# Two graph-attention and mixture-of-experts layers: scores read from PSUM, token numbers kept in the payload buffers, unread products around TensorE's waits

## The chip, the cores and the metric
The kernel runs on one core of a Trainium2 chip. The metric is the device time of one launch in microseconds; lower is better. All data are float32 in HBM; the products of the experts are done in pairs of float16 parts.

## What is computed
8192 tokens of 128 features (128 graphs of 64 nodes) pass through two layers. Each layer adds a graph attention over its normalised input, and then a mixture of eight experts of which each token uses two. The reference, cut to what matters (`_L0_...` and `_L1_...` differ in weights, masks and in that only layer 0 normalises inside its experts):
```
x = x + gat0(layernorm(x), adj)     # e = leaky_relu(s_src_i + s_dst_j, 0.2)
x = x + moe0(layernorm(x))          # e = where(adj == 0, -1e9, e)
x = x + gat1(layernorm(x), adj)     # alpha = softmax(e); out = alpha @ (x W)
x = x + moe1(layernorm(x))          # layer 1: mask -9e15, relu on the result

logits = x @ Wr + br; top_p, top_idx = top_k(softmax(logits), 2)
y = gelu(x @ W1[e] + b1[e]) @ W2[e] + b2[e]     # for both experts of a token
out = w[0] * y[0] + w[1] * y[1]
```

## The kernel before
Tokens are worked in 8 blocks (`NBLK`) of 1024, each 8 tiles (`TILES`) of 128. Each layer `L` has two stages.

**Routing** (`blocks(L)` on every engine). For each block: layer norm of the input (VectorE `statistics`, ScalarE `norm_input`), transposes on TensorE (`transpose_input`), attention scores and features (`features`; the scores lie in `bank[2]`), masking and maximum on VectorE (`scores`), exponentials on ScalarE, attention products on TensorE, residual sum and second statistics on VectorE (`add_attention`), then the router: `route` finds the two best experts, `ranks` on TensorE counts earlier tokens of the same expert, `places` turns that into row numbers (`slot`). GpSimd then sends the payload `pay` of the block (normalised features in float16 pairs, the token's number in column D, its expert in column D + 1) with 16 indirect scatters of 128 rows into `row_buf` (L456), which so becomes sorted by expert. In layer 1 the block's input is the sum of three loads: x of layer 0 and its two expert results. `arrive` waits for them and multiplies the results by their weights (L969), `take_in` adds them (L977).

The order on VectorE is written out by hand in `step(i, d)` of its `blocks`: take in block n+1, first statistics of n+1 with `route(n-1)` woven between its operations, `low_parts(n-1)`, `add_attention(n)` with `places(n-1)` woven in, `scores(n+1)`, `arrive(n+2)`. Buffers `xin`, `yin`, `pay`, `slot` and `x1w` are double (index q = n mod 2). On ScalarE the order is `attention(n)`, high parts, router exponentials, `norm_input(n+1)`, `input_columns(n+1)`, `copy_scores(n+1)` (L739, the scores from PSUM to `e_sb`), `normalise` of the new x, `copy_features(n+1)`.

`keep_busy(times)` issues products of 512 columns on TensorE whose result nobody reads: 10 and 7 a block in layer 0, 0 and 8 in layer 1, and 112 at the start of layer 1.

**Groups** (`groups(L)`). The sorted rows are worked in 71 groups (`NG`) of 256 rows, each of one expert. Once the routing is done VectorE makes the tables of groups (`group_tables`) and splits the weights of the experts into float16 parts (`split_first`, signal `w_ready`). SyncE waits for the tables, writes padding rows behind each expert's rows (L380), waits for all scatters, and loads groups `AHEAD` = 4 deep (`load_group`: a register load of the row number, then the DMA, L389 and L390). TensorE transposes a group (L614), multiplies up (L628) and down (L642), ScalarE copies (L808) and applies Gelu (L815), VectorE splits the hidden values (`split`, L1201 and L1205), marks rows of padding (`place`), adds the bias (`finish`, L1218), and GpSimd scatters the results (L464) into `y_buf` by token number. Every engine runs the groups in turns of 8. Semaphores order everything; each engine works strictly in its own order.

The token numbers of a block come from `tok_run`, copied into the payload (L1015) and raised by 1024 per block (L1036); between the layers it is set anew (L1247):
```
V.tensor_copy(pay[q][:, :, D], tok_run[:, :])
...
V.tensor_scalar(tok_run[:, :], tok_run[:, :], float(BLK), None, ALU.add)
V.tensor_scalar(pay[q][:, :, D + 1], r1[:, :], -1.0, float(NE), ALU.mult, ALU.add)
```

## Time and profile before
| | us |
|---|---|
| median of 3 runs | 965.69 (958.6 to 968.75) |
| the profiled execution | 966.77 |
| its span, first to last instruction | 964.9 |
| mean granted TensorE clock | 0.832 |
| TensorE busy | 688.7 (71%) |
| VectorE busy | 734.9 (76%) |
| ScalarE busy | 499.7 (52%) |
| GpSimd busy | 556.4 (58%) |

Times in the profile are microseconds from the first instruction. PE is TensorE (PEld its weight loads), DVE VectorE, ACT ScalarE, POOL GpSimd, SP SyncE; a q behind an engine's name is its sequencer. L456 is line 456 of the kernel before. The granted clock is a share of the full clock of 2.4 GHz: 1.00, or 0.50 for 1.2 GHz. In a timeline a row is start, duration, engine, line, operation, out<-in, count, and in brackets the idle time of the engine just before it and what ended it ("issue": nothing that the profile shows).

### The profile page before, as it was taken

The page shows a single profiled execution, that of the slowest core. Times are in us where ns is not written, and L with a number is a line of the kernel's source. Part 1 is how long each engine was busy: PE and PEld are TensorE (multiplying, and loading weights), DVE is VectorE, ACT ScalarE, POOL GpSimd, SP SyncE. Part 2 cuts the span into 40 slices and gives each one's busy share as a digit, 9 for nine tenths or more (in the row PEclk, how much of TensorE's full clock was granted, in tenths as well). Part 3 has the DMA queues.
Part 4 walks back from the last instruction along what each step waited for, and adds up shares of the span by engine and source line. Part 5 has one row for each costly group of instructions (what it writes and reads, how often), then busy time and mean ns, then how long its engine had stood idle before and what let it go on. Part 6 is the DMA issues. An engine that isn't in the chain of part 4 may idle for free.

```text
span 964.9 us, 23945 instructions
## 1 busy us (share of the span) xinstructions
PE 688.7 (71%) x6353; PEld 562.8 (58%) x6384; DVE 734.9 (76%) x2554; ACT 499.7 (52%) x1129; POOL 556.4 (58%) x544
## 2 busy tenths in 40 slices
PE   3877788550999999999977878987305777777600
PEld 2655466450999999998455656776204655566400
DVE  6678988752899999998478888887544788788628
ACT  2556655410777777775146655556304655555334
POOL 0036777775376677767100766666772777777720
PEclk9978977855999999999987777668657999999855
DMA  8373333332233323326432444222232333333757
GB/s 220 110 168 111 104 96 97 91 98 73 67 94 86 87 81 85 88 78 174 142 103 82 132 141 140 86 83 67 69 116 73 103 107 96 96 100 102 234 224 315
DMA packets 129397, 111.45 MB, mean 116 GB/s; under 512 B 30306, under 2 KB 112681, under 8 KB 129352
## 3 DMA queue, kind: packets, MB, share of 16 engines
q1 hardware_dynamic: 112072, 77.04, 28.6%
q0 software_dynamic: 17280, 33.87, 10.7%
q8 instruction: 21, 0.34, 0.2%
q14 instruction: 24, 0.20, 0.1%
HBM read 60.32 MB, written 52.36 MB: 117 GB/s over the span
## 4 chain that ended last, share of the span: by engine, by line
PE 32%; DVE 25%; issue 19%; POOL 12%; ACT 6%; DMA 4%; SPq 1%; POOLq 1%; DVEq 1%; ACTq 0%
PE bank L628 9%; PE bank L642 9%; POOL row_buf L456 6%; POOL y_buf L464 5%; PE bank L519 5%; DVE stat L906 3%; PE bank L516 3%; ACT xn L703 2%; PE bank L500 2%; DMA y_buf<-g_y,g_dst 2%; DVE xin L977 2%; DVE yin L969 2%; DVE x1w L996 2%; PE bank L614 2%; DVE e_msk L956 1%
## 5 line engine op out<-in xcount | busy, mean ns | idle before, releaser
L456 POOL DMA_INDIRECT row_buf<-pay,slot x256 | 264.0, 1031 | 233.4 <-DVE slot L1070 155.2
L464 POOL DMA_INDIRECT y_buf<-g_y,g_dst x284 | 292.2, 1029 | 135.9 <-issue 86.1
L808 ACT ACTIVATE g_xT<-bank 128x512 f16<-128x512 f16 x142 | 84.9, 598 | 167.4 <-PE bank L614 165.2
L628 PE MATMUL bank<-g_xT,w 128*128 128x256 f16 x1278 | 169.0, 279 | 1.7 <-ACT g_xT L808 1.0
L628 PEld LDWEIGHTS bank<-g_xT,w 128*128 x1278 | 118.8, 100 | 20.9 <-issue 2.8
L614 PE MATMUL bank<-ident,g_in 128*128 128x128 f16 x568 | 57.4, 225 | 84.6 <-DMA g_in<-row_buf 73.4
L815 ACT ACTIVATE xn<-bank,b_cols 128x256 f32<-128x256 f32 x216 | 86.8, 474 | 23.9 <-PE bank L628 16.0
L642 PE MATMUL bank<-w,g_h 128*128 x1260 | 85.7, 221 | 18.9 <-DVE g_y L1218 18.7
L642 PEld LDWEIGHTS bank<-w,g_h 128*128 128x128 f16 x1260 | 76.8, 98 | 28.4 <-issue 26.3
L815 ACT ACTIVATE xt<-bank,b_cols 128x256 f32<-128x256 f32 x210 | 84.4, 475 | 15.7 <-PE bank L628 12.1
L614 PEld LDWEIGHTS bank<-ident,g_in 128*128 128x128 f16 x568 | 37.2, 100 | 92.9 <-issue 72.1
L1190 DVE TENSOR_SCALAR g_k<-g_in,grp_e 128x2 f32<-128x2 f32 x142 | 34.4, 242 | 45.0 <-DMA g_in<-row_buf 36.8
L703 ACT ACTIVATE xn<-xin,nmr,rstd 128x128 f32<-128x128 f32 x128 | 50.8, 479 | 31.6 <-DVE nmr L943 31.6
L568 PE MATMUL bank<-cst,tri 128*128 128x512 bf16 x272 | 65.3, 381 | 2.0 <-issue 0.4
L1218 DVE SCALAR_TENSOR_TENSOR g_y<-bank,b_bc 128x256 f32<-128x256 f32 x142 | 59.6, 420 | 0.9 <-issue 0.3
L519 PEld LDWEIGHTS bank<-to_score,xnT 128*128 128x128 f32 x256 | 47.6, 279 | 20.5 <-issue 20.5
L519 PE MATMUL bank<-to_score,xnT 128*128 128x64 f32 x256 | 53.1, 375 | 0.0
L568 PEld LDWEIGHTS bank<-cst,tri 128*128 128x128 bf16 x302 | 30.3, 101 | 31.5 <-issue 1.3
L1215 DVE CAST g_dst<-g_row 128x2 uint32<-128x2 f32 x142 | 26.7, 188 | 27.9 <-DMA y_buf<-g_y,g_dst 27.6
L642 PE MATMUL bank<-w,xnT 128*128 x648 | 45.9, 223 | 2.3 <-DVE g_y L1218 2.3
L642 PE MATMUL bank<-w,xtT 128*128 x648 | 44.0, 221 | 3.7 <-DVE g_y L1218 3.3
L536 PE MATMUL bank<-h_sb,pair_eT 128*128 128x137 f32 (+1 forms) x256 | 44.0, 340 | 3.6 <-ACT pair_eT L693 3.6
(194 smaller groups left out, 1365.2 us busy)
## 6 DMA issues: line engine op xcount, KB each, us to landing
g_in<-row_buf SPq DMA_DIRECT2D x142, 130.0 KB, 2.2
yin<-y_buf SPq DMA_DIRECT2D x20, 512.0 KB, 5.3
x_buf<-x1w SPq DMA_DIRECT2D x16, 520.0 KB, 5.2
xin<-x_buf SPq DMA_DIRECT2D x10, 520.0 KB, 4.3
y_buf<-g_y,g_dst POOLq DMA_INDIRECT x284
xin<-in_x_dram SPq DMA_DIRECT2D x8, 512.0 KB
adj_in<-in_adj_dram SPq DMA_DIRECT2D x16, 256.0 KB, 3.6
row_buf<-pay,slot POOLq DMA_INDIRECT x256, 2.6
```

Source lines behind the costliest of these rows:

```text
L456: pool.indirect_dma_start(row_buf[L][:, :], bass.IndirectOffsetOnAxis(ap=slot[q][:, k, t:t + 1], axis=0), pay[q][:, t, :], None).then_inc( ...
L464: pool.indirect_dma_start(y_buf[L][:, :], bass.IndirectOffsetOnAxis(ap=g_dst[k][:, t:t + 1], axis=0), g_y[k][:, t, :], None, bounds_check= ...
L519: last = nc.tensor.matmul(bank[2][:, t * NODES:(t + 1) * NODES], xnT[:, t, :], to_score[:, 2 * L, :], start=False, stop=(t % 4 == 3), skip ...
L536: last = nc.tensor.matmul(att_tile[L][t], pair_eT[:, t, :], h_sb[:, t, H_AT:H_AT + att_w[L]], start=True, stop=True)
L568: nc.tensor.matmul(bank[0][:, :], tri16[:, :], idle_rows, start=True, stop=True)
L614: last = nc.tensor.transpose(x_ps[q][:, hl, t * P:(t + 1) * P], rows16[:, t, hl * D:(hl + 1) * D], ident16[:, :])
L628: last = nc.tensor.matmul(dst, w[:, bass.ds(e * (2 * HID[L]) + (wp * HID[L] + c * P), P)], g_xT[q][:, xp, :], start=(m == 0), stop=(m == 2))
L642: last = nc.tensor.matmul(bank[5 + k % 2][:, t * D:(t + 1) * D], hid[:, hp, c, t * P:(t + 1) * P], w[:, bass.ds(e * (2 * HID[L]) + (2 * c ...
L703: last = nc.scalar.activation(dst[:, t, :], src[:, t, :], ACT.Identity, bias=nmr[:, t:t + 1], scale=rstd[:, t:t + 1])
L808: nc.scalar.activation(g_xT[q][:, :, :], x_ps[q], ACT.Copy).then_inc(s.gT_sb, 1)
L815: nc.scalar.activation(g_act[q][:, c, :], bank[2 * q + c // 2][:, (c % 2) * GRP:(c % 2 + 1) * GRP], ACT.Gelu, bias=b1_cols[L][:, bass.ds(e ...
L1218: V.scalar_tensor_tensor(g_y[k][:, :, :], bank[5 + k % 2][:, 0:GT * D].rearrange("p (t d) -> p t d", d=D), 1.0 / (S_H * S_W), flat[:, bass ...
```

## The change
- **Scores.** ScalarE's copy of the scores is gone; VectorE reads `bank[2]` itself. To keep the result, the mask is applied first, with its value divided by the slope 0.2, and the leaky maximum second. Still four operations of 512 columns.
- **Order on VectorE.** Only in the first block `scores(n+1)` stands ahead of `arrive(n+2)`; in all others behind it.
- **Routing steps.** Both `pay` buffers hold the token numbers all the time and are raised by 2048 in place; the expert code of a row is written straight into column D + 1 as 8 minus the expert, and the table `grp_m` compares with that. `tok_run`'s step, the conversion of the code, the copy and one of two `hot_pos` products go. Between the layers both buffers are filled anew, behind a wait for all scatters of layer 0.
- **TensorE.** In layer 1 it waits for the first statistics of the next block and issues 8 more unread products. At the start of the groups of both layers it loads the registers of the first two experts first, waits until GpSimd has begun the last block's scatters, and issues 96 unread products ahead of the first transposes.
- **SyncE** loads the row numbers of the first four groups ahead of its wait for the scatters.
- **First group.** VectorE finishes group 0 before it places and splits group 2.

```diff
+SLOPE = 0.2
+IDLE_START, IDLE_LOOP, IDLE_ST1, IDLE_GROUPS = 112, 8, 8, 96
...
+                early = [sp.value_load(grp_ri[0:1, k:k + 1], min_val=0, max_val=ROWS - GRP) for k in range(AHEAD)]
                 for q in range(2):
                     sp.wait_ge(s.scattered[q], 16 * TOP * TILES * NBLK // 2)
...
-                    load_group(k, k)
+                    load_group(k, k, early[k])
...
                     keep_busy(IDLE_ATT[L])
+                    if L == 1 and not last:
+                        pe.wait_ge(SL[L].st1, n + 2)
+                        keep_busy(IDLE_ST1)
...
                 pe.wait_ge(w_ready[L], 1)
+                es = experts(0, 2)
+                pe.wait_ge(pool_turns, L * (NBLK + NG) + NBLK)
+                with pe.Fori(0, IDLE_GROUPS // IDLE_LOOP):
+                    keep_busy(IDLE_LOOP)
                 for k in range(2):
                     to_feature_rows(k, 0)
-                es = experts(0, 2)
...
-            def copy_scores(L, n):
-                s = SL[L]
-                act.wait_ge(s.e_ps, n + 1)
-                nc.scalar.activation(e_sb[:, :], bank[2][:, :], ACT.Copy).then_inc(s.e_copied, 1)
...
+            def file_under(numbers):
+                for q in range(2):
+                    last = V.tensor_scalar(pay[q][:, :, D], numbers, float((q - 2) * BLK), None, ALU.add)
+                return last
...
-                dve.wait_ge(s.e_copied, n + 1)
-                ch.did(V.scalar_tensor_tensor(e_act[:, :], e_sb[:, :], 0.2, e_sb[:, :], ALU.mult, ALU.max))
+                dve.wait_ge(s.e_ps, n + 1)
+                ch.did(V.scalar_tensor_tensor(e_msk[:, :], keep[:, :], MASKED[L] / SLOPE, bank[2][:, :], ALU.add, ALU.min))
                 ch.wait()
-                ch.did(V.scalar_tensor_tensor(e_msk[:, :], keep[:, :], MASKED[L], e_act[:, :], ALU.add, ALU.min))
+                ch.did(V.scalar_tensor_tensor(e_act[:, :], e_msk[:, :], SLOPE, e_msk[:, :], ALU.mult, ALU.max))
...
-                V.tensor_copy(pay[q][:, :, D], tok_run[:, :])
+                V.tensor_scalar(pay[q][:, :, D], pay[q][:, :, D], 2.0 * BLK, None, ALU.add)
...
-                        V.tensor_scalar(tok_run[:, :], tok_run[:, :], float(BLK), None, ALU.add)
-                        V.tensor_scalar(pay[q][:, :, D + 1], r1[:, :], -1.0, float(NE), ALU.mult, ALU.add)
...
-                for k in range(TOP):
-                    V.tensor_tensor(hot_pos[:, k, :, :], hot[:, k, :, :], pos[:, :, :], ALU.mult)
+                V.tensor_tensor(hot_pos[:, :, :, :], hot[:, :, :, :], pos[:, :, :].unsqueeze(1).to_broadcast([P, TOP, TILES, NE]), ALU.mult)
...
-                    if not (last or over):
+                    if first:
                         scores(L, n + 1)
                     if not (before_last or last or over):
                         arrive(L, *block_at(i, d + 2))
+                    if not (first or last or over):
+                        scores(L, n + 1)
...
+                V.tensor_scalar(grp_m[:, :], grp_e[:, :], -1.0, float(NE), ALU.mult, ALU.add)
...
+                        if very_first:
+                            finish(0, 0, 0, es[0])
                         if not last or k + 2 < n:
                             place(g + 2, a, per_turn * i + (k + 2) // AHEAD)
                             split(g + 2, a)
...
-                    ch.did(V.tensor_copy(tok_run[:, :], cst[:, C_TOK:C_TOK + TILES]))
+                    for q in range(2):
+                        dve.wait_ge(SL[0].scattered[q], 16 * TOP * TILES * NBLK // 2)
+                    ch.did(file_under(cst[:, C_TOK:C_TOK + TILES]))
                 group_tables(L)
```

How the rows stand on VectorE at the end of layer 0's routing, before (`end_i` opens the tables of groups, `grp_ri` closes them):
```order
L1070 CAST slot<-slot_f 128x16 [waits dve_chain]
L1246 MEMSET h_sb 128x8
L1247 COPY tok_run<-cst 128x8
L1122 CAST end_i<-base_run 128x8 [waits slots_ready0]
L1123 TENSOR_TENSOR cnt<-base_run,cst 128x8
```
and now:
```order
L1074 CAST slot<-slot_f 128x16 [waits dve_chain]
L1257 MEMSET h_sb 128x8
L860 TENSOR_SCALAR pay<-cst 128x8 [waits scattered01,scattered00]
L860 TENSOR_SCALAR pay<-cst 128x8
L1128 CAST end_i<-base_run 128x8 [waits slots_ready0]
L1129 TENSOR_TENSOR cnt<-base_run,cst 128x8
```
The refill of the two payload buffers, with its wait for both scatter semaphores, stands where one copy stood, ahead of all the tables.

TensorE at the start of layer 0's groups, before (`w_stage` is the last product of the routing stage, `g_in` the first transpose of a group):
```order
L681 MATMUL bank<-vec_cols,w_stage 128x1 x31
L614 MATMUL bank<-ident,g_in 128x128 [waits g_loaded0_0,w_ready0,tables0]
L614 MATMUL bank<-ident,g_in 128x128 x3
L614 MATMUL bank<-ident,g_in 128x128 [waits g_loaded0_1]
L614 MATMUL bank<-ident,g_in 128x128 x3
L279 TENSOR_LOAD grp_ei
```
and now (`tri` are the unread products, in a loop of 12 turns):
```order
L688 MATMUL bank<-vec_cols,w_stage 128x1 x31
L278 TENSOR_LOAD grp_ei [waits w_ready0,tables0]
L657 UNCONDITIONAL_BRANCH [waits pool_turns]
L569 MATMUL bank<-cst,tri 128x512 x8
L657 REGISTER_ALU
L657 COMPARE_AND_BRANCH
L618 MATMUL bank<-ident,g_in 128x128 [waits g_loaded0_0]
```
The register load and the products stand behind the split weights and ahead of the first transpose.

VectorE in a steady block of layer 1, before (`nmr` ends the second statistics):
```order
L943 SCALAR_TENSOR_TENSOR nmr<-msum,rstd 128x8 [waits dve_chain]
L954 SCALAR_TENSOR_TENSOR e_act<-e_sb 128x512 [waits e_copied1]
L956 SCALAR_TENSOR_TENSOR e_msk<-keep,e_act 128x512 [waits dve_chain]
L959 TENSOR_REDUCE e_max<-e_msk 128x8 [waits dve_chain]
L961 TENSOR_TENSOR e_dif<-e_msk,e_max 128x512 [waits dve_chain]
L969 TENSOR_TENSOR yin<-yin,xin 128x2048 [waits x_in11]
```
and now:
```order
L950 SCALAR_TENSOR_TENSOR nmr<-msum,rstd 128x8 [waits dve_chain]
L976 TENSOR_TENSOR yin<-yin,xin 128x2048 [waits x_in11]
L961 SCALAR_TENSOR_TENSOR e_msk<-keep,bank 128x512 [waits e_ps1]
L963 SCALAR_TENSOR_TENSOR e_act<-e_msk 128x512 [waits dve_chain]
L966 TENSOR_REDUCE e_max<-e_act 128x8 [waits dve_chain]
L968 TENSOR_TENSOR e_dif<-e_act,e_max 128x512 [waits dve_chain]
```
The multiply of the next results, with its wait for their load, has moved ahead of the four operations on the scores.

## Rows read from the trace of the kernel before
**Rows 1.** Busy time of each engine by stage (windows), all engines
```profile
core 0: us, PE busy (x) PEld busy (x) DVE busy (x) ACT busy (x) POOL busy (x), PEclk, DMA share, GB/s
...
62.60:235.80 173.20, 114.48 (x689) 88.49 (x694) 125.25 (x592) 77.41 (x170) 126.93 (x128) 0.74 0.35 97
235.80:464.00 228.20, 218.55 (x2871) 199.88 (x2877) 200.69 (x568) 154.93 (x357) 151.22 (x142) 0.98 0.33 91
...
532.30:727.60 195.30, 123.90 (x732) 101.52 (x736) 142.40 (x536) 91.63 (x203) 137.07 (x128) 0.68 0.34 102
```
**Rows 2.** Timeline of GpSimd in layer 0's routing: a block's first scatter
```profile
170.16 0.96 POOL L456 DMA_INDIRECT row_buf<-pay,slot  x1 [2.38 <-DVE slot L1070]
```
**Rows 3.** Chain that ended last, end of layer 0's routing: start, us, what
```profile
233.43 2.33 DMA row_buf<-pay,slot
```
**Rows 4.** Timeline of VectorE and TensorE from the tables to the first groups
```profile
203.51 0.17 DVE L1122 CAST end_i<-base_run 128x8 int32<-128x8 f32 x1
...
208.58 0.20 DVE L1149 CAST grp_ri<-grp_b 128x71 int32<-128x71 f32 x1
...
214.15 3.25 DVE L1171 TENSOR_SCALAR w<-w_stage,gain 128x512 f16<-128x512 f32 x8
...
217.43 5.41 DVE L1173 SCALAR_TENSOR_TENSOR w<-w_stage,gain,w 128x512 f16<-128x512 f32 x8
...
238.88 0.58 PE L614 MATMUL bank<-ident,g_in 128*128 128x128 f16 x4 [24.95 <-DMA g_in<-row_buf]
...
248.99 1.48 PE L628 MATMUL bank<-g_xT,w 128*128 128x256 f16 x12
```
**Rows 5.** Windows with TensorE's granted clock (PEclk), columns as rows 1
```profile
238.90:245.30 6.40, 5.67 (x33) 4.01 (x34) 1.48 (x5) 3.36 (x8) 0.00 (x0) 0.53 0.33 81
...
490.80:494.60 3.80, 3.78 (x19) 3.49 (x20) 3.70 (x5) 2.27 (x4) 0.00 (x0) 0.56 0.00 0
```
**Rows 6.** Timeline of VectorE in a steady block of layer 1
```profile
586.77 0.69 DVE L954 SCALAR_TENSOR_TENSOR e_act<-e_sb 128x512 f32<-128x512 f32 x1 [2.25 <-ACT e_sb L739]
...
589.56 2.28 DVE L969 TENSOR_TENSOR yin<-yin,xin 128x2048 f32<-128x2048 f32 x1
```
**Rows 7.** Timeline of ScalarE, score copies of layer 1's blocks 0 and 1
```profile
485.97 0.60 ACT L739 ACTIVATE e_sb<-bank 128x512 f32<-128x512 f32 x1 [2.64 <-PE bank L519]
...
508.71 0.60 ACT L739 ACTIVATE e_sb<-bank 128x512 f32<-128x512 f32 x1 [5.31 <-PE bank L519]
```
**Rows 8.** Timeline of GpSimd in layer 1's routing: first scatters of two blocks
```profile
558.13 0.96 POOL L456 DMA_INDIRECT row_buf<-pay,slot  x1 [3.50 <-DVE slot L1070]
...
583.93 0.96 POOL L456 DMA_INDIRECT row_buf<-pay,slot  x1 [3.50 <-DVE slot L1070]
```
**Rows 9.** Timeline of GpSimd at the start of layer 1's groups
```profile
741.93 1.38 POOL L464 DMA_INDIRECT y_buf<-g_y,g_dst  x1 [15.63 <-DVE g_y L1218]
...
744.91 0.97 POOL L464 DMA_INDIRECT y_buf<-g_y,g_dst  x1 [0.30 <-DVE g_y L1218]
```
**Rows 10.** Line 279, register loads: count, ns min/median/max
```profile
L279 PEldq TENSOR_LOAD <-grp_ei x20: 555/1109/1207, 239.9 to 894.9; - x20
```
**Rows 11.** Timeline of TensorE's weight loads, unread products at layer 1's start
```profile
456.26 23.90 PEld L568 LDWEIGHTS bank<-cst,tri 128*128 128x128 bf16 x112
```
**Rows 12.** Lines 1036, 1218 and 1173 by themselves, columns as rows 10
```profile
L1036 DVE TENSOR_SCALAR tok_run<-tok_run x16: 163/168/380, 51.9 to 693.8; 128x8 f32<-128x8 f32 x16
...
L1218 DVE SCALAR_TENSOR_TENSOR g_y<-bank,b_bc x142: 408/418/426, 252.0 to 919.4; 128x256 f32<-128x256 f32 x142
...
L1173 DVE SCALAR_TENSOR_TENSOR w<-w_stage,w x8: 418/418/426, 706.9 to 709.3; 128x256 f16<-128x256 f32 x8
```
**Rows 13.** Timeline of VectorE from the split weights to layer 1's second result
```profile
709.76 0.06 DVE L1179 MEMSET g_k<- 128x2 f32 x1
730.73 0.23 DVE L1190 TENSOR_SCALAR g_k<-g_in,grp_e 128x2 f32<-128x2 f32 x1 [20.90 <-DMA g_in<-row_buf]
...
742.44 0.41 DVE L1218 SCALAR_TENSOR_TENSOR g_y<-bank,b_bc 128x256 f32<-128x256 f32 x1
```
**Rows 14.** DMA issues of the page: KB each, us from issue to landing
```profile
xin<-x_buf SPq DMA_DIRECT2D x10, 520.0 KB, 4.3
```

More of the change, by code:

```diff
@@ L227, in gnn_moe_kernel @@
         past_n = sb("past_n", [P, NG, NE])
-        grp_e, grp_b, grp_c, grp_r = (sb(n, [P, NG]) for n in ("grp_e", "grp_b", "grp_c", "grp_r"))
+        grp_e, grp_m, grp_b, grp_c, grp_r = (sb(n, [P, NG]) for n in ("grp_e", "grp_m", "grp_b", "grp_c", "grp_r"))
         grp_ei, grp_ri = sb("grp_ei", [P, NG], I32), sb("grp_ri", [P, NG], I32)
@@ L778, in step @@
                         input_columns(L, n + 1)
-                    if not last:
-                        copy_scores(L, n + 1)
                     act.wait_ge(s.st2, n + 1)
@@ L790, in blocks @@
                 input_columns(L, 0)
-                copy_scores(L, 0)
                 step(0, 0, first=True)
@@ L1231, in turn @@
                         g, a = SPAN * i + k, (k + 2) % AHEAD
+                        very_first = isinstance(g, int) and g == 0
+                        if very_first:
+                            finish(0, 0, 0, es[0])
                         if not last or k + 2 < n:
@@ L1234, in turn @@
                             split(g + 2, a)
-                        finish(g, k % AHEAD, per_turn * i + k // AHEAD, es[k])
+                        if not very_first:
+                            finish(g, k % AHEAD, per_turn * i + k // AHEAD, es[k])
                 turn(0)
```

34 lines of the change are left out of this document (17 added, 17 removed).

## The prediction
> **What bounds the kernel now.** I read the busy shares of the stages first. The two routing stages (62.6 to 235.8 us in layer 0, 532.3 to 727.6 in layer 1) and layer 0's groups between them hold 597 of the 965 us, and in the routing no engine is full [rows 1]. So I asked, stage by stage, which wait ends last.
>
> Layer 0's routing runs at GpSimd's pace. It has 128 indirect scatters of 0.96 us with 0.30 between them (the pause that such rows show), 1.26 each, 16 to a block: 20.2 us a block. In its timeline it waits for a slot table only twice, 2.38 us at 170.16 and the same at 85.27 [rows 2]; 0.30 of each is the usual pause, so 2 x 2.08 = 4.2 us is all that a faster VectorE can give there. The chain ends in the last scatter's landing (233.43 + 2.33 = 235.76) [rows 3].
>
> Beside those last scatters VectorE makes the tables of groups (203.51 to 208.78) and splits the weights (214.15 to 222.84), and TensorE begins the first group at 238.88 after 24.95 us of nothing [rows 4]. The reader is to see that tables and weights are ready 16 us before they are wanted: cover, not path.
>
> Layer 0's groups are TensorE's (218.6 busy of 228.2) [rows 1], at the full clock after a cold start: granted clock 0.53 up to 245.3 [rows 5]. Whatever delays the first of them delays all, up to the start of layer 1.
>
> In layer 1's routing VectorE has work for all but one long wait: 2.25 us at 586.77 for ScalarE's copy of the scores (0.60 us by itself [rows 7]); then four operations, then the 2.28 us multiply of the next results at 589.56 [rows 6]. GpSimd waits 3.50 us there per block, and its blocks are 25.8 us apart (558.13 to 583.93) [rows 8]. Layer 1's groups are GpSimd's: its first scatter starts at 741.93, its third at 744.91, and from there it hardly waits [rows 9].
>
> **The change in layer 0: what the new wait costs.** The token numbers now live in both payload buffers, and before they are filled again VectorE waits for all 128 scatters of layer 0. Queued behind that wait are the tables and the split weights, and behind these SyncE's pads and rows, and on TensorE the register load and the 96 unread products. What was hidden is now serial:
> - last landing: 235.76 less 4.2 (both gaps close, since the copy of 0.60 us and two short operations per block go) = 231.6;
> - two short fills, 0.3, and tables, 5.3 (208.78 - 203.51) [rows 4]: 237.2;
> - bias sum and split, 8.8 (214.04, the end of what stands before 214.15, to 222.84) [rows 4]: 246.0;
> - TensorE's register load, 0.56 at the shortest [rows 10]: 246.6;
> - 96 products. In the trace 112 of them took 23.90 us at the full clock, 0.213 each [rows 11], so 20.5. They begin cold; TensorE worked at half clock for 3.8 us (490.8 to 494.6) and for 6.4 us (238.9 to 245.3) before it was granted the full one [rows 5], which adds half of that, 1.9 to 3.2; I take 2.6. First group at 269.7.
>
> Against 238.88 that is +30.8. SyncE's pads and early rows (from 237.2) land well inside this. Back comes the warm start: from the first transposes to the fourth group's up-products the trace takes 10.1 us (238.88 to 248.99) [rows 4], mostly at half clock. At the full one ScalarE's copies and activations set the pace, worked out at 7.5 to 8. I take 2.4 back: layer 0 costs **+28.4**, bounds 26 and 31. The early register loads and the group order give nothing more there, because the products cover them.
>
> **The change in layer 1.** There is no wait for the scatters here, so tables and split stay beside them.
> - Up to the first slot table: two copies of 0.60 go from the path, with their hand-over 1.3, and short operations, 0.3. TensorE's eight products after the statistics come where it had sat idle. ScalarE waited 5.31 us for score products at half clock and 2.64 for the same at the full one [rows 7]; I give 4 in 5 that the second block's are warm now: 2.7 x 0.8 = 2.2. Together -3.8, bounds -1.5 and -4.6.
> - Five steady blocks (of the seven, the first keeps its order and the last but one has no next results): the multiply moves in front of the scores, into the 2.25 us of waiting. VectorE is then free of waits, and its whole block falls from 25.8 by that and by about 0.25 of dropped short operations (three a block; each row reads 0.17, and they overlap by half) [rows 6, 12]. I take 2.3 each, for some late input: -11.5. Bounds: 0.6 (the copy alone, if the multiply just waits for its load) and 3.2, where GpSimd has no gap left (3.50 - 0.30) [rows 8].
> - The last blocks: the copy, -0.7.
> - The first group: split weights ready at 709.76 [rows 13], plus 0.6, plus 23.1 of products is 733.5 against 730.7, so 2.8 late at equal shifts; I count VectorE 1.5 further ahead of GpSimd than before, hence 1.3 late. Warm, and with the first group finished ahead of the third's split, the second result (in the trace 12.1 us after the rows came at 730.7, 742.85) [rows 13] comes at 9.9. GpSimd's steady queue starts 2.0 earlier (it could not start the third scatter before 744.91 even with the result at 742.85) [rows 9]. -2.0, bounds +1 and -4.
>
> Layer 1: -3.8 - 11.5 - 0.7 - 2.0 = **-18.0**, bounds about -9 and -24.
>
> Reading the scores from PSUM I price at nothing: a 128x256 operation of this kind took 418 ns (median) with its input in PSUM and 418 from SBUF [rows 12]. The Trainium skill, VectorE: DVE Perf Modes, section on the TRN2 errata, gives a PSUM source 120 cycles of fixed cost and an SBUF source 58; at 0.96 GHz that is an estimate of 65 ns more on each read, about 1 us over the kernel if all are on the path, on the slow side. These rows don't agree with it.
>
> Sum: 28.4 - 18.0 = +10.4. Against the profiled execution (span 964.90, time 966.77) that is 977.2; its own time stands 1.1 over the median of the runs shown, 965.69, so I predict **976**.
>
> **Rivals.**
> 1. *Layer 1 pays for layer 0* (not slower). Place: layer 1's five steady blocks. If VectorE falls below GpSimd's 22.6 us a block, GpSimd's 3.2 is the price: -16.0 for the five, -4.6 before them, -0.7, and -3 at the first group: -24.3. With +26 to +28 in layer 0 the sum is +2 to +4: 969. It decides from a gain of 18.7 in layer 1 on, where the sum falls under 1%. For: two thirds of the gap are the named wait. Against: VectorE's own work, 25.8 - 2.5 = 23.3, stays above 22.6.
> 2. *The multiply's load is late* (slower still). It needs the sums of the block after next, whose load is issued when the present block's sum is done and takes 4.3 us [rows 14]; VectorE comes for it once its second statistics are done, at 584.5 (586.77 - 2.25) [rows 6], and nothing held it 5 us later, where it stood before. If it lands 1.5 us late, or TensorE stays cold in the first block, layer 1 gives 11 instead of 18: +17, 983.
> 3. *The wait for the scatters is covered* (faster). If tables and weights came in time after all, as before, layer 0 would keep its -4 and lose only what the products run over: start at 219, end at 242, first group +3, warm start -2: about +1, and the sum is -17: 949. (These three times are against the median too.) For: 16 us of slack on VectorE [rows 4]. Against: all of the slack stood before the last landing, and in the new order the tables stand behind it.
>
> **Chances.** Forecast with its own spread (972 to 981) 0.62, rival 1 0.17, rival 2 0.16, rival 3 0.05. About 1% (9.7 us) is what a measurement of this kernel can tell from no change. My forecast lies on that line: of its 0.62 I put 0.36 over it, 0.25 under it and 0.01 below -1%. With rival 2 slower is 0.52, with rival 1 same is 0.42, with rival 3 faster is 0.06. The range takes in the near ends of rivals 1 and 2: 968 to 984.
>
> **What would show it.** Right: VectorE's table operations in layer 0 start only after the last scatter has landed, near 232; the first transposes of groups come near 270, straight behind 96 products whose clock steps up after 4 to 6 us; layer 1's blocks are 23.3 to 23.6 us apart and VectorE's wait ahead of the scores is gone; TensorE keeps the full clock through layer 1's score products; the first scatter of results in layer 1 comes 6 to 8 us after the first transposes (11.2 before). Wrong: the first group of layer 0 before 260; layer 1's blocks still over 25 us, or at 22.6 with GpSimd never idle; a new wait ahead of the multiply.

## The result, and the profile after

The changed kernel took **975.72 us** (median of 4 executions, 974.5 to 977.74), the kernel before 965.63 (4 executions, 958.6 to 968.75): ratio 1.0125, 95% interval 1.007 to 1.0181, so slower by about 1%. Its profiled execution has a span of 975.8 us (time 977.74), 10.9 more than the one shown of before. Executions over 1.5% longer than the fastest of the same kernel in their set count as slow and stay out of every median, range and ratio below; the profiled one of `c_late_64_0` (an experiment below) is among them, so no rows of it are shown.

I followed one event after another through both traces. First GpSimd's timeline in the kernel before: the last result of layer 0, in layer 1 the first scatters of blocks 0 and 5, the last scatter of rows and the last of results.

```profile
461.87 0.97 POOL L464 DMA_INDIRECT y_buf<-g_y,g_dst  x1 [0.30 <-issue]
...
532.32 0.96 POOL L456 DMA_INDIRECT row_buf<-pay,slot  x1 [69.48 <-DVE slot L1070]
...
661.68 0.96 POOL L456 DMA_INDIRECT row_buf<-pay,slot  x1 [3.51 <-DVE slot L1070]
...
725.34 0.96 POOL L456 DMA_INDIRECT row_buf<-pay,slot  x1 [0.30 <-issue]
...
924.96 0.97 POOL L464 DMA_INDIRECT y_buf<-g_y,g_dst  x1 [0.30 <-issue]
```

The same events in the changed kernel, with the first scatter of block 1 and the first results (they answer to [rows 8, 9]):

```profile
489.43 0.97 POOL L465 DMA_INDIRECT y_buf<-g_y,g_dst  x1 [0.30 <-issue]
555.90 0.96 POOL L457 DMA_INDIRECT row_buf<-pay,slot  x1 [65.50 <-DVE slot L1074]
...
578.97 0.96 POOL L457 DMA_INDIRECT row_buf<-pay,slot  x1 [0.87 <-DVE slot L1074]
...
671.41 0.96 POOL L457 DMA_INDIRECT row_buf<-pay,slot  x1 [0.88 <-DVE slot L1074]
...
751.00 1.38 POOL L465 DMA_INDIRECT y_buf<-g_y,g_dst  x1 [15.34 <-DVE g_y L1225]
...
754.18 0.97 POOL L465 DMA_INDIRECT y_buf<-g_y,g_dst  x1 [0.40 <-issue]
...
936.00 0.97 POOL L465 DMA_INDIRECT y_buf<-g_y,g_dst  x1 [0.31 <-issue]
```

The pause of GpSimd at the head of a block of layer 1 has gone from 3.50 to 0.87 us, and blocks are 23.07 us apart instead of 25.8 (578.97 - 555.90). Set against each other:

| event | before | after | lag | this stretch gave | predicted |
|---|---|---|---|---|---|
| layer 0: first transposes of groups | 238.88 | 269.14 | +30.3 | +30.3 | +30.8 |
| fourth group's up-products | 248.99 | 276.71 | +27.7 | -2.5 | -2.4 |
| last scatter of results, layer 0 | 461.87 | 489.43 | +27.6 | -0.2 | 0 |
| first scatter of rows, layer 1 | 532.32 | 555.90 | +23.6 | -4.0 | -3.8 |
| first scatter of block 5 | 661.68 | 671.41 | +9.7 | -13.9 | -11.5 |
| first scatter of results, layer 1 | 741.93 | 751.00 | +9.1 | -0.7 | -0.7 and part of -2.0 |
| last scatter of results | 924.96 | 936.00 | +11.0 | +2.0 | rest of -2.0 |
| end of the span | 964.9 | 975.8 | +10.9 | -0.1 | 0 |

In layer 0 VectorE's timeline shows the new wait and what stands in series behind it (answering to [rows 3, 4]):

```profile
230.22 0.25 DVE L860 TENSOR_SCALAR pay<-cst 128x8 f32<-128x8 f32 x2 [35.34 <-DMA row_buf<-pay,slot]
...
235.32 0.20 DVE L1156 CAST grp_ri<-grp_b 128x71 int32<-128x71 f32 x1
...
235.53 3.24 DVE L1178 TENSOR_SCALAR w<-w_stage,gain 128x512 f16<-128x512 f32 x8
238.81 5.39 DVE L1180 SCALAR_TENSOR_TENSOR w<-w_stage,gain,w 128x512 f16<-128x512 f32 x8
...
250.34 0.23 DVE L1197 TENSOR_SCALAR g_k<-g_in,grp_m 128x2 f32<-128x2 f32 x1 [6.01 <-DMA g_in<-row_buf]
```

and TensorE's timeline what stands behind the weights:

```profile
245.93 3.19 PE L569 MATMUL bank<-cst,tri 128*128 128x512 bf16 x7 [40.54 <-issue]
249.34 19.96 PE L569 MATMUL bank<-cst,tri 128*128 128x512 bf16 x77 [0.22 <-issue]
269.14 0.61 PE L618 MATMUL bank<-ident,g_in 128*128 128x128 f16 x8
...
276.71 1.47 PE L632 MATMUL bank<-g_xT,w 128*128 128x256 f16 x12
```

The last scatter has landed at 230.22, the tables follow (to 235.5), the split weights (to 244.2), and the 96 products run until 269.1. The first rows are there at 250.34: the last 18.8 us before the first group are unread products alone. (Records of a few of the 96 are missing.)

In a steady block of layer 1 VectorE's timeline has no wait left ahead of the scores or of the multiply (answering to [rows 6]):

```profile
602.67 0.17 DVE L950 SCALAR_TENSOR_TENSOR nmr<-msum,rstd 128x8 f32<-128x8 f32 x1
602.78 2.29 DVE L976 TENSOR_TENSOR yin<-yin,xin 128x2048 f32<-128x2048 f32 x1
604.99 0.68 DVE L961 SCALAR_TENSOR_TENSOR e_msk<-keep,bank 128x512 f32<-128x512 f32 x1
```

But TensorE's timeline of that block tells something that the prediction had not reckoned with:

```profile
600.32 1.10 PE L520 MATMUL bank<-to_score,xnT 128*128 128x64 f32 x8
601.26 2.00 PE L524 MATMUL bank<-gw,xnT 128*128 128x128 f32 x16
```

The last score products end at 601.42, before VectorE is done with its statistics at 602.84. In this block there was no wait to hide. In the kernel before the same eight products took 1.97 us instead of 1.10 and ended at 586.11, 1.6 after the statistics (584.53); here are TensorE's timeline and the windows around it (columns as rows 1), with granted clock 0.50, the lower of the two levels:

```profile
584.14 1.97 PE L519 MATMUL bank<-to_score,xnT 128*128 128x64 f32 x8
...
602.88 0.20 PE L545 MATMUL bank<-hot_any,tri 128*128 128x64 bf16 x1 [3.39 <-DVE rinv L989]
```

```profile
579.00:583.00 4.00, 3.92 (x16) 2.80 (x16) 3.86 (x23) 1.11 (x3) 1.12 (x2) 0.50 0.53 148
583.00:587.00 4.00, 4.00 (x18) 3.16 (x18) 1.55 (x11) 0.86 (x2) 2.46 (x3) 0.50 0.61 185
```

In the changed kernel the same stretch of this block has the full clock:

```profile
597.00:601.00 4.00, 3.89 (x30) 2.65 (x29) 3.90 (x20) 1.66 (x4) 3.09 (x4) 1.00 0.41 101
```

So two explanations of the 13.9 us stood open: ORDER (the multiply fills the wait) and CLOCK (the eight extra products keep the clock up, and the wait is never made). In layer 0 one was to be confirmed, SERIAL (the new wait puts the tables, the weights and the 96 products one behind the other after the last landing).

### The profile page after: what moved, and what is told of

The parts are those of the page before. It is cut to its first block, busy times and chain, and to the rows that moved or that the text cites. A ratio compares the mean times of both kernels' runs of the same rounds, so it can differ in the third digit from the quotient of the medians.

```text
span 975.8 us, 24411 instructions
## 1 busy us (share of the span) xinstructions
PE 728.7 (75%) x6577; PEld 580.0 (59%) x6632; DVE 727.9 (75%) x2511; ACT 491.0 (50%) x1113; POOL 556.4 (57%) x544
## 4 chain that ended last, share of the span: by engine, by line
PE 34%; DVE 30%; issue 19%; POOL 8%; ACT 3%; DMA 3%; POOLq 1%; SPq 1%; DVEq 0%; ACTq 0%
PE bank L632 9%; PE bank L646 9%; POOL y_buf L465 5%; PE bank L569 5%; DVE stat L913 4%; PE bank L520 3%; POOL row_buf L457 3%; DVE xin L984 2%; PE bank L618 2%; DVE x1w L1003 2%; PE bank L517 2%; PE bank L501 2%; DMA y_buf<-g_y,g_dst 1%; DVE pay L1052 1%; DMA yin<-y_buf 1%
## 5 line engine op out<-in xcount | busy, mean ns | idle before, releaser
L569 PE MATMUL bank<-cst,tri 128*128 128x512 bf16 x496 | 122.6, 392 | 60.6 <-issue 55.9
L569 PEld LDWEIGHTS bank<-cst,tri 128*128 128x128 bf16 x550 | 55.4, 101 | 121.3 <-issue 63.4
L618 PE MATMUL bank<-ident,g_in 128*128 128x128 f16 x568 | 56.6, 224 | 23.6 <-issue 14.4
L1197 DVE TENSOR_SCALAR g_k<-g_in,grp_m 128x2 f32<-128x2 f32 x142 | 34.3, 241 | 34.8 <-DMA g_in<-row_buf 26.4
L520 PEld LDWEIGHTS bank<-to_score,xnT 128*128 128x128 f32 x256 | 40.8, 243 | 17.5 <-issue 17.5
L646 PEld LDWEIGHTS bank<-w,xnT 128*128 128x128 f16 x648 | 42.4, 102 | 8.7 <-issue 6.2
L520 PE MATMUL bank<-to_score,xnT 128*128 128x64 f32 x256 | 45.8, 336 | 0.0
```

Of the source, the lines that this page charges most:

```text
L520: last = nc.tensor.matmul(bank[2][:, t * NODES:(t + 1) * NODES], xnT[:, t, :], to_score[:, 2 * L, :], start=False, stop=(t % 4 == 3), skip ...
L569: nc.tensor.matmul(bank[0][:, :], tri16[:, :], idle_rows, start=True, stop=True)
L618: last = nc.tensor.transpose(x_ps[q][:, hl, t * P:(t + 1) * P], rows16[:, t, hl * D:(hl + 1) * D], ident16[:, :])
L646: last = nc.tensor.matmul(bank[5 + k % 2][:, t * D:(t + 1) * D], hid[:, hp, c, t * P:(t + 1) * P], w[:, bass.ds(e * (2 * HID[L]) + (2 * c ...
```

## Experiments

The changed kernel's time is always that of the section above; it was not taken again beside the later sets. So a difference of two medians from different sets is rougher than a difference of two traces.

### First set: the order, the eight products, and the place of the refill

Order undone (`a1_scores_first`), the changed kernel with

```diff
-                    if first:
+                    if not (last or over):
                         scores(L, n + 1)
                     if not (before_last or last or over):
                         arrive(L, *block_at(i, d + 2))
-                    if not (first or last or over):
-                        scores(L, n + 1)
```

> Changed kernel (975.7 us) with the scores ahead of the next results in every block, as in the kernel before. Theory ORDER (the prediction's): the multiply of the next results fills VectorE's wait for the scores, so without the new order a wait of about 2 us comes back in each of the five steady blocks of layer 1: blocks near 25.1 us apart instead of 23.07, about 986 us. Rival CLOCK: TensorE's eight extra products keep it at the full clock, and its score products end (601.4 in the trace of the changed kernel) before VectorE is done with the second statistics (602.8), so no wait is left to fill: blocks stay 23.1 apart, 975 to 977 us.

Products undone (`a2_no_products`):

```diff
-IDLE_START, IDLE_LOOP, IDLE_ST1, IDLE_GROUPS = 112, 8, 8, 96
+IDLE_START, IDLE_LOOP, IDLE_ST1, IDLE_GROUPS = 112, 8, 0, 96
```

> Changed kernel with none of the eight unread products behind the statistics in layer 1 (the wait for the statistics stays), new order kept. ORDER: the multiply, 2.29 us, still covers the later score products: blocks stay 23.1 apart; only the second block's scores are late, by 2 to 3 us: 978. CLOCK: TensorE falls to half clock in the score products, the wait for them comes back beyond what the multiply covers or the input columns come late: blocks 24 or more, 983 or more.

Both of these edits (`a3_neither`):

> Both undone: scores ahead of the next results and no eight products. In the kernel before, score products ended 1.6 us after the second statistics (586.1 against 584.5). Both theories: VectorE waits about 1.6 us in each of five blocks, blocks near 24.7 apart, +8, and +2.5 for the second block: 986. If ORDER alone holds, this is the same as with the order alone undone; if CLOCK alone holds, the same as with the products alone taken out; if either edit is enough by itself, this one alone is slow.

Measured: 979.68, 979.96 and 986.36 us (978.65 to 980.87, 978.85 to 982.99, 984.46 to 989.57). How far apart the first scatters of layer 1's blocks are, in GpSimd's timeline of each (us; the first five are the steady blocks):

| kernel | intervals |
|---|---|
| before | 25.81 25.80 25.82 26.11 25.82, 21.81 21.14 |
| changed | 23.07 23.27 23.06 23.07 23.04, 21.60 20.98 |
| order undone | 24.96 23.30 23.31 23.30 23.32, 22.48 20.97 |
| products undone | 23.06 24.45 23.05 23.05 23.03, 21.76 20.99 |
| both undone | 25.05 23.31 23.30 23.32 24.68, 23.42 20.99 |

ORDER expected 25.1 in all five blocks. With the order undone four of the five keep almost all of the gain (23.3), so there the order is not its source. The first (24.96) loses 1.9: its score products ran at half clock although the eight products stand ahead of them, and VectorE waited for them.

```profile
558.10 0.69 DVE L961 SCALAR_TENSOR_TENSOR e_msk<-keep,bank 128x512 f32<-128x512 f32 x1 [1.62 <-PE bank L520]
```

In the changed kernel the score products of this block were at half clock too (TensorE's timeline), but its VectorE did not wait for them, and the block took 23.07: here the multiply did fill the wait.

```profile
552.71 1.97 PE L520 MATMUL bank<-to_score,xnT 128*128 128x64 f32 x8
```

With the products undone the blocks hold as well, and CLOCK's 24 or more is wrong too. In two of the five the score products ran at half clock (one row of TensorE's below), and these took 23.06 and 23.05: the new order hides the wait where there is one. One block waits for its load (the 24.45). Ahead of the first slot table VectorE's wait for the second block's scores is 0.62 us in the changed kernel and 3.75 without the products. Rows without the products:

```profile
534.83 0.69 DVE L961 SCALAR_TENSOR_TENSOR e_msk<-keep,bank 128x512 f32<-128x512 f32 x1 [3.75 <-PE bank L520]
...
582.51 2.29 DVE L976 TENSOR_TENSOR yin<-yin,xin 128x2048 f32<-128x2048 f32 x1 [1.11 <-DMA xin<-x_buf]
...
601.93 1.97 PE L520 MATMUL bank<-to_score,xnT 128*128 128x64 f32 x8
```

With both undone three of five blocks still are 23.3 apart. Two wait for scores, 1.68 and 1.33 us:

```profile
559.44 0.69 DVE L961 SCALAR_TENSOR_TENSOR e_msk<-keep,bank 128x512 f32<-128x512 f32 x1 [1.68 <-PE bank L520]
...
654.07 0.69 DVE L961 SCALAR_TENSOR_TENSOR e_msk<-keep,bank 128x512 f32<-128x512 f32 x1 [1.33 <-PE bank L520]
```

In these two the score products ran at half clock, in the other three at the full one. This was the surprise that the next set had to explain: in three blocks neither edit seemed needed.

The late refill (`a4_fill_late`), the changed kernel with

```diff
                 if L == 0:
                     V.memset(h_sb[:, :, H_END:H_END + 1], 1.0)
+                group_tables(L)
+                split_first(L)
+                if L == 0:
                     for q in range(2):
                         dve.wait_ge(SL[0].scattered[q], 16 * TOP * TILES * NBLK // 2)
                     ch.did(file_under(cst[:, C_TOK:C_TOK + TILES]))
-                group_tables(L)
-                split_first(L)
```

> Changed kernel with the wait for layer 0's scatters and the refill of the token numbers moved behind the group tables and the split weights. Theory SERIAL (the prediction's): the wait puts tables (5), weights (9) and the 96 products (23) behind the last landing; moved, tables and weights are ready near 219, the products end near 242 instead of 269, so the layer's groups start 27 us sooner: 949 us. Rival: something else delays the groups (the pads, the register loads, TensorE's wait for GpSimd's turn), and the gain is under 15: 961 or more.

Measured: 951.54 us (949.21 to 953.45), ratio to the kernel before 0.9847 (0.9772 to 0.9921). TensorE's timeline:

```profile
218.22 22.21 PE L569 MATMUL bank<-cst,tri 128*128 128x512 bf16 x84 [10.43 <-issue]
240.26 0.61 PE L618 MATMUL bank<-ident,g_in 128*128 128x128 f16 x8
```

The groups start 28.9 us sooner than in the changed kernel (269.14 - 240.26). SERIAL holds; the median is 24.2 lower, 2.5 short of what I had expected, the profiled span 28.4. Rows are there at 233.3 (VectorE's first operation on them), so the products still hold up the first group, by 7 us.

### Second set: one edit at a time on the kernel before

The 96 products taken out in both layers (`b1_groups0`), the changed kernel with

```diff
-                with pe.Fori(0, IDLE_GROUPS // IDLE_LOOP):
-                    keep_busy(IDLE_LOOP)
```

> Changed kernel (975.7 us) without the 96 unread products ahead of the groups, in both layers; the wait for the scatters stays. Theory SERIAL: in layer 0 the rows land at 250.3 and the first group no longer waits for the products' end at 268.9, 18.6 sooner, less about 2.4 for a cold start; in layer 1 rows come at 739.5 and the products end at 743.6, but a cold start takes back what that gives (first result 11.2 us after the rows before, 11.5 now), so 0 to -1: 959 us. Rival: the warm start is worth much more than 2.4 us, since the half clock lasts longer or comes back: 965 or more.

Measured: 959.24 us (957.47 to 963.01), 16.5 less than the changed kernel and on the number expected; the ratio to the kernel before is 0.9999 (0.9966 to 1.0032). TensorE's timeline starts the groups as soon as the rows come:

```profile
250.36 0.59 PE L618 MATMUL bank<-ident,g_in 128*128 128x128 f16 x4 [43.62 <-DMA g_in<-row_buf]
```

From here to the last scatter of results (472.78) it is 222.4 us, against 220.3 in the changed kernel (489.43 - 269.14): the warm start is worth 2.1 and costs 18.8. In layer 1 I had expected 0 to 1 us, and the products cost more there. GpSimd's pause between the last scatter of rows and the first of results was 12.4 us instead of 15.3 (GpSimd's timeline):

```profile
733.60 1.04 POOL L465 DMA_INDIRECT y_buf<-g_y,g_dst  x1 [12.44 <-DVE g_y L1227]
```

ScalarE's copy of the scores put back into the changed kernel (`b2_copy_kept`), VectorE's first operation of the scores reading it:

```diff
+                nc.scalar.activation(e_sb[:, :], bank[2][:, :], ACT.Copy).then_inc(s.e_copied, 1)
...
-                dve.wait_ge(s.e_ps, n + 1)
-                ch.did(V.scalar_tensor_tensor(e_msk[:, :], keep[:, :], MASKED[L] / SLOPE, bank[2][:, :], ALU.add, ALU.min))
+                dve.wait_ge(s.e_copied, n + 1)
+                ch.did(V.scalar_tensor_tensor(e_msk[:, :], keep[:, :], MASKED[L] / SLOPE, e_sb[:, :], ALU.add, ALU.min))
```

> Changed kernel with ScalarE's copy of the scores put back (VectorE reads them from SBUF), new order and the eight products kept. Theory CLOCK: score products end 1.4 us before VectorE's second statistics and the multiply stands ahead too, so a copy of 0.6 is hidden in the steady blocks (23.1 apart); ahead of the first slot table two copies with hand-over cost 1.3: 977 us. Rival READ (the direct read from PSUM is what shortens the blocks): about 0.7 to 1.3 more in each of five blocks, 981 to 984 us. A slower read from PSUM would show as time given back, under 976.

Measured: 980.69 us (978.08 to 983.42), 5.0 more. Not by the steady blocks: they are 23.06, 23.35, 23.06, 23.04 and 23.09 apart. Layer 0's last scatter of results comes 2.5 us later (491.93 against 489.43), layer 1's first slot table another 1.9 (VectorE's first two waits for scores are 4.37 and 1.25 against 3.74 and 0.62: twice 0.63). READ, as I had put it, is wrong, and CLOCK had left out layer 0.

The wait alone on the kernel before (`b4_wait_alone`):

```diff
                 if L == 0:
                     V.memset(h_sb[:, :, H_END:H_END + 1], 1.0)
+                    for q in range(2):
+                        dve.wait_ge(SL[0].scattered[q], 16 * TOP * TILES * NBLK // 2)
                     ch.did(V.tensor_copy(tok_run[:, :], cst[:, C_TOK:C_TOK + TILES]))
```

> The kernel before (965 us) with one thing added: VectorE waits for all of layer 0's scatters ahead of the group tables. Theory SERIAL: tables (5.3) and weights (8.8) start at 235.8; the weights are ready at 250, and SyncE's pads and rows, which took 14.8 us from the tables' end to the first rows in the changed kernel's trace, land at 256. First group 17 us later than at 238.9: 980 to 982 us. Rival: part of it is hidden (rows or weights come in time after all): under 976.

Measured: 978.41 us, from 972.68 to 984.79. In the profiled execution (the fastest) the first transposes come at 256.12, 17.2 after the kernel before, and layer 0's last scatter of results at 479.88, 18.0 after: SERIAL. Yet the span is only 5.9 longer, for in layer 1, where not one instruction differs, its blocks are 23.55 us apart (23.55, 23.54, 23.56, 23.54, 23.56), with ScalarE's copy and the old order in place. VectorE's timeline, and TensorE's:

```profile
597.48 0.17 DVE L943 SCALAR_TENSOR_TENSOR nmr<-msum,rstd 128x8 f32<-128x8 f32 x1
597.58 0.69 DVE L954 SCALAR_TENSOR_TENSOR e_act<-e_sb 128x512 f32<-128x512 f32 x1
```

```profile
613.71 0.20 PE L545 MATMUL bank<-hot_any,tri 128*128 128x64 bf16 x1 [0.58 <-DVE rinv L989]
...
618.63 1.10 PE L519 MATMUL bank<-to_score,xnT 128*128 128x64 f32 x8
```

and its windows (columns as rows 1):

```profile
606.00:610.00 4.00, 4.00 (x19) 3.70 (x19) 3.72 (x25) 2.46 (x4) 2.92 (x4) 0.50 0.84 194
610.00:614.00 4.00, 3.42 (x26) 2.17 (x26) 3.67 (x18) 2.56 (x8) 3.25 (x3) 0.85 0.60 234
614.00:618.00 4.00, 3.08 (x32) 2.19 (x27) 3.93 (x12) 2.88 (x7) 3.09 (x4) 1.00 0.19 53
```

So the same instructions give both. The kernel before has **two rhythms** in layer 1. In the cold one TensorE idles 3.39 us ahead of the ranks, its score products run at half clock, VectorE waits 2.25 us for them, and a block takes 25.8. In the warm one it idles 0.58, has its half clock earlier in the block (in the attention, 606 to 610), the score products run at the full one, VectorE never waits, and a block takes 23.55. A rhythm can hold over all five blocks, as here and in the kernel before, or change over between them, as with both edits undone. The profile that the prediction was worked from is one of the cold rhythm, and five blocks at 23.55 would make its 966.77 us about 955. The second block, ahead of the first slot table, is another such place: at the full clock it would take 3.1 more off. The kernel before's executions beside all these runs took 953.2 to 973.3 us, where the changed kernel's took 974.5 to 977.74. By this estimate mixed rhythms give 952 to 967; for the times above that I have no trace.

The eight products alone on the kernel before (`b5_products_alone`):

```diff
                     keep_busy(IDLE_ATT[L])
+                    if L == 1 and not last:
+                        pe.wait_ge(SL[L].st1, n + 2)
+                        keep_busy(IDLE_ST1)
```

> The kernel before (965 us) with one thing added: in layer 1 TensorE waits for the statistics and makes eight unread products ahead of the ranks and the score products. Theory CLOCK: the score products run at the full clock, end about 2.7 us sooner, and VectorE's wait of 2.25 us goes with old order and copy in place: blocks 25.8 to 23.6 us apart in five blocks, and 2.2 ahead of the second block: 951 to 954 us. Theory ORDER (the prediction's): without the new order and the direct read the wait stays for the most part: 961 to 963 us, the second block's part alone.

Measured: 956.52 us (953.14 to 961.77), ratio 0.9972 (0.9937 to 1.0008) to a kernel before whose median beside these runs was 960.3. Blocks: 23.54, 23.54, 23.54, 23.86, 23.56, all with score products at the full clock. CLOCK's blocks are there; 2.5 to 5.5 us of the time are not. The products do not improve on the warm rhythm, and the first set shows that they don't force it in every block.

### Third set: the rest of the pairs, and versions without what costs

The order alone on the kernel before (`b6_order_alone`; the diff of the first experiment, the other way round), and the read from PSUM alone (`b7_read_alone`: no copy, the two operations of the scores as in the changed kernel):

> The kernel before with one thing changed: the multiply of the next results stands ahead of the scores in all blocks but the first. Theory BOTH (from the last runs): the wait of 2.25 us exists only in executions where TensorE's score products run at half clock (blocks 25.8 apart, 23.55 at the full clock), and the multiply hides it there: blocks 23.3 to 23.6 apart whatever the clock, first slot table unchanged, 955 to 958 us, and a narrower spread than the kernel before (953 to 971). Rival: the order covers nothing, since the multiply's load or the statistics of the input come later: same times and spread as the kernel before, 961 to 966.

> The kernel before with one thing changed: VectorE reads the scores from PSUM, ScalarE's copy goes. Theory BOTH: each wait for scores is 0.63 us shorter, so 1.3 ahead of layer 1's first slot table, 0.6 in each steady block at half clock (25.8 becomes 25.2) and nothing at the full clock; layer 0 ends 2.5 sooner, as it ended 2.5 later with the copy put back: 957 to 961 us. Rival READ COSTS: a read from PSUM is slower than one from SBUF by more than the copy's gain; blocks 23.8 or more at the full clock, no gain.

Measured: order 956.48 us (954.24 to 958.46), ratio 0.9943 (0.9909 to 0.9976); blocks 23.79, 23.53, 23.33, 23.81, 23.32. The spread of 4.2 us over 10 executions, where the kernel before had 956.03 to 969.84 beside it, is what BOTH expected, and the trace shows why: in three of the five blocks the score products ran at half clock, and VectorE waits in none. The order hides the cold wait. (BOTH is the theory of this set: the wait exists only where the clock is half, and either edit takes it away.) Read 958.15 (951.79 to 963.29), ratio 0.9972 (0.9922 to 1.0022): blocks 25.15, 23.57, 23.56, 23.86, 23.57. Its first is a block of the cold rhythm with 1.60 of waiting instead of 2.25. Layer 0 ends 4.6 sooner than in the kernel before (457.29 against 461.87; I had expected 2.5), and layer 1's first scatter comes 7.7 sooner (524.67 against 532.32). The other 3.1 us are 4.4 less of waiting for the scores of the first two blocks, against layer 0's results loaded 1.3 later after their last scatter. The clock of the second block is 3.1 of the 4.4: its score products ran at the full clock here and with the order alone, with none of the eight products, and VectorE waited 0.61 and 1.24 for them instead of 4.37. The rival READ COSTS has nothing for it.

All thirteen traces that can be read, five steady blocks each, put side by side:

| | blocks with score products at half clock | VectorE's wait for the scores in these, us | in the others |
|---|---|---|---|
| old order (6 kernels, 30 blocks) | 9 | 1.33 to 2.25 in each | none |
| new order (7 kernels, 35 blocks) | 7 | none | none |

Of the 30 such blocks without the eight products 13 were at half clock, of the 35 with them 3. The second block of the layer was at the full clock in all seven traces with the products and in two of six without. With one trace a kernel these counts show well where the wait stands, and only roughly how often.

Two versions with the late refill, one with 64 unread products ahead of layer 0's groups and none ahead of layer 1's (`c_late_64_0`), one with none at all (`c_late_0`):

```diff
-                with pe.Fori(0, IDLE_GROUPS // IDLE_LOOP):
-                    keep_busy(IDLE_LOOP)
+                idle_groups = [64, 0][L]
+                if idle_groups:
+                    with pe.Fori(0, idle_groups // IDLE_LOOP):
+                        keep_busy(IDLE_LOOP)
```

> Changed kernel with the late refill, 64 unread products ahead of layer 0's groups and none ahead of layer 1's. With the late refill and 96 products the rows of layer 0 were there at 233.3 and the products ended at 240.3; 32 fewer end at 233.4: -6.8 us. In layer 1 the first result came 13.9 us after the last scatter with 96 products and 12.4 with none: -1.5. 951.5 - 8.3 = 943 us. Rival: half clock in the groups of layer 1 takes the gain back: 946 or more.

> As the last, but no unread products in layer 0 either. It measures what the warm start is worth: the rows come at the same 233.3, the first groups run at half clock. Theory: 2.4 us (the prediction's value) later than with 64 products: 945.5 us. Rival: nothing, since SyncE's rows set the pace of the first groups: 943; or 5 and more, since the half clock lasts: 948.

Measured: 943.5 (940.98 to 944.12) and **942.72 us** (942.27 to 944.13), ratios 0.9824 (0.9746 to 0.9902) and 0.9812 (0.9734 to 0.989). TensorE's timeline of the second:

```profile
234.55 1.15 PE L618 MATMUL bank<-ident,g_in 128*128 128x128 f16 x8 [28.72 <-DMA g_in<-row_buf]
...
243.63 1.48 PE L632 MATMUL bank<-g_xT,w 128*128 128x256 f16 x12
```

From the first transposes to the fourth group's up-products it takes 9.1 us cold and 7.6 warm (276.71 - 269.14); to the last scatter of results 222.3 (456.84 - 234.55) against 220.6 with the late refill and 96 products (460.85 - 240.26). The warm start is worth 1.5 to 2 us in the trace and nothing that shows in the time. The last kernel beats both kernels of this case: 33 us under the changed one, some 18 under the one before (1.9%).

## Why the prediction was right, and where not

The time came out at 975.72 against 976.0, and the sum in the trace at +10.9 against +10.4. Not every step under it held: the gain of the five blocks had another cause in four of them and was 2.4 larger, the first groups of layer 1 missed by 3.7 the other way, and the base was one execution's. That the total is 0.3 off is in part luck.

- **Layer 0, +28.4: right, and shown.** Measured +27.7 at the fourth group. Putting the wait alone into the kernel before gave +17.2 at the first transposes, moving it behind the tables and weights took 28.9 away, leaving the 96 products out 18.8. Terms: last landing 230.2 for 231.6 (what went ahead of the first slot table of layer 0 was not in my sum: that block's first scatter moved by -1.6, from 62.59 to 60.97), weights ready 244.2 for 246.0, from there to the first product 1.7 for the 0.6 of one register load at its shortest, products 23.4 for 23.1, warm start 2.5 for 2.4.
- **To layer 1's first slot table, -3.8: the sum held (-4.0), its terms less so.** The copies give 2 x 0.63 = 1.26 (I had 1.3). The warm score products of the second block take VectorE's wait from 3.75 to 0.62, 3.1 where I had 2.2; layer 0's results were loaded 0.5 later after their last scatter (VectorE's first multiply of them comes 8.4 us behind it, 7.9 before), and the 0.3 of short operations doesn't show. The 3.1 is also one of the clock: the second block was warm in two of six traces without the products.
- **Five steady blocks, -11.5 by the multiply moved into the wait: this step failed in four blocks of five, and the size was 2.4 short.** -13.9, blocks 23.07 for 23.3 to 23.6. I read 2.25 us of waiting as a property of the code, and it is one of TensorE's clock in that one execution. In the changed kernel's trace only the first of the five has score products at half clock, and there the multiply filled the wait as predicted; in the other four the wait was never made. My own rows hinted at it: the wait for score products was 5.31 us at half clock and 2.64 at the full one [rows 7], and I used them for the second block alone. The order by itself hides it (23.3 to 23.8), with the eight products it is rarer (score products at half clock in 3 of 35 blocks against 13 of 30), and in some executions it isn't there with neither (23.55, and three blocks of five with both undone); where it isn't there, neither edit has anything to gain from it. I had also predicted the full clock through all of layer 1's score products, which one block missed. What is left from 23.55 to 23.06 are the dropped operations and 0.24 a block that the new order gives besides (23.30 against 23.06), whose place I did not resolve.
- **The base.** I set the sum against a profile of the cold rhythm and took off 1.1 for the median. Against an execution of the warm one (955 by the estimate above) the change costs some 20 us. That the medians stood 10.1 apart depends on how many of the kernel before's few executions fell into either rhythm; the same kernel's median was 960.3 beside the second set and 960.5 beside the third, which would make it 15. My argument did not hold this spread.
- **First groups of layer 1, -2.0, bounds +1 and -4: wrong.** Measured -0.1 up to the third scatter of results (its lag is 754.18 - 744.91 = 9.3, that of the last scatter of rows 9.35) and +1.7 up to the last, outside the bounds. I had VectorE gain 1.5 us on GpSimd; it gained none (weights +9.36, last scatter +9.35). The products ended at 743.58, 4.0 after the rows at 739.53, not 1.3, and ate the warm start: without them the first result comes 2.9 sooner. The loss after that, 1.8 us, is in GpSimd's 142 scatters (142.5 us busy for 140.6). From first to last of them it took 183.0 to 185.6 us over all of these kernels whatever the edit, so its cause stays open and it can't be put down to the change. (The bounds that I gave for the whole of layer 1, -9 and -24, are narrower than those of its terms, which add up to -4.2 and -25.3.)
- **PSUM read at nothing: right.** VectorE's first operation of the scores, by itself (count, ns min/median/max), from PSUM in the changed kernel and from SBUF in the one with the copy put back:

```profile
L961 DVE SCALAR_TENSOR_TENSOR e_msk<-keep,bank x16: 677/686/689, 27.5 to 671.9; 128x512 f32<-128x512 f32 x16
```

```profile
L970 DVE SCALAR_TENSOR_TENSOR e_msk<-keep,e_sb x16: 683/691/703, 28.2 to 676.5; 128x512 f32<-128x512 f32 x16
```

The 65 ns more that the prediction estimates from the Trainium skill, VectorE: DVE Perf Modes, section on the TRN2 errata, aren't seen: the median of the reads from PSUM is 5 ns shorter.
- **Rivals.** Rival 1's place was the right one: the five blocks gave 13.9 of the 16.0 that it named, with 0.57 us of GpSimd's pause left in each. Rival 2's late load exists: VectorE waited 1.11 us for it in one block without the eight products and 0.97 in one without the 96, but never in the changed kernel's trace. Rival 3's number, 949, is near what the refill behind the tables gives (951.54), but in the kernel as changed nothing covered the wait.

## What to carry to other kernels

Before a wait is made to go by an edit, ask whether it stands in every execution of the kernel: where an engine's clock changes within a loop, the loop can have two rhythms, and times of one kernel that spread by 1.4% (956.03 to 969.84) while another's spread by 0.4% (the order alone, 954.24 to 958.46) are a sign of it. A wait that only serves the next layer belongs behind everything that the present one still needs from that engine; here its place alone was worth 24 us. Products that warm TensorE up are free only until the moment when the real operands are there: ahead of layer 0's groups they earned 2 us and cost 19.

## What the hardware showed that was not expected

- TensorE's half clock (0.50 of the full one, 1.2 of 2.4 GHz) is not tied to a place in the code. With the same instructions it lay on the score products (579 to 587, with 3.39 us of idling ahead of such a block's ranks) or on the attention (606 to 610, with 0.58 of idling ahead of the ranks and the full clock from 614), and the block took 25.8 or 23.55 us. It could fall straight behind work: in the changed kernel's first steady block TensorE ran its 15 unread products until 548.6 at the full clock (1.00 from 547 to 551), and the score products from 552.7 took 1.97 us for 1.10 (0.50 from 555 to 559).
- A cold start of the groups costs little. In the last kernel, after 28.7 us of idling, the granted clock was back at the full one by 240, within 6 us of the first transposes, and all of it was worth 1.5 to 2 us (windows, columns as rows 1):

```profile
234.00:237.00 3.00, 2.17 (x13) 1.41 (x14) 0.39 (x2) 1.09 (x2) 0.00 (x0) 0.50 0.56 132
237.00:240.00 3.00, 3.00 (x23) 2.43 (x21) 0.69 (x2) 1.98 (x5) 0.00 (x0) 0.67 0.18 44
240.00:243.00 3.00, 3.00 (x41) 2.79 (x39) 2.90 (x8) 1.86 (x6) 0.00 (x0) 1.00 0.00 0
```
- The indirect scatters of results took 140.6 to 142.5 us for 142 in two executions with hardly any pause over 0.30 between them, a difference as large as several of the terms above.
